# The stores of the experts' quads move from SyncE's DMA queue to ScalarE's

## What was changed

The store of a quad's results, with its two waits for the evictions, leaves SP's instruction stream. ScalarE issues it after its own half of the eviction, on its own DMA queue, where until now only the normed result tiles went. Sizes, buffers, semaphores and their counts stay as they are.

```diff
@@ SP
-                g0 = (c // 2) * GH
                 for i in range(QH):
-                    q = (c % 2) * QH + i
                     n = c * QH + i
-                    for b in range(2):
-                        sp.wait_ge(o_ok[b], ONE + n + 1)
-                    sp.dma_start(S["I"][g0:g0 + GH, 4 * q:4 * q + 4, :], out[n % NO][:]).then_inc(stored[n % NO], 16)
                     if n + NF < STEPS * QH:
                         load_weights(n + NF)
                     m = in_layers(c, i)
@@ ACT
+            def store_quad(c, i):
+                g0, q, n = (c // 2) * GH, (c % 2) * QH + i, c * QH + i
+                for b in range(2):
+                    act.wait_ge(o_ok[b], ONE + n + 1)
+                act.dma_start(S["I"][g0:g0 + GH, 4 * q:4 * q + 4, :], out[n % NO][:]).then_inc(stored[n % NO], 16)
+
             for c in range(STEPS):
...
                 for i in range(QH):
                     keep_out(act, nc.scalar.copy, 0, c * QH + i)
+                    store_quad(c, i)
                     m = in_layers(c, i)
                     if m is not None:
                         close(m)
```

## The program it belongs to

```python
grouped = x.reshape(B, g, t, d)                                  # g = 256 groups, t = 32
logits = jnp.einsum('bgtd,des->bgtes', grouped, controller) + tie
perm = (logits == jnp.max(logits, axis=-3, keepdims=True)).astype(x.dtype)
dispatched = jnp.einsum('bgtd,bgtes->bgesd', grouped, perm)
inner = jax.nn.relu(jnp.einsum('bgesd,desf->bgesf', dispatched, f1) + bias)
intermediate = jnp.einsum('bgesf,esfd->bgesd', inner, f2)
out = jnp.einsum('bgesd,bgtes->bgtd', intermediate, perm)
x = _layernorm(x + out.reshape(B, L, d), axis=-1)
```

## Baseline

| what | value |
|---|---|
| time, median of 3 runs | 2247.01 us (2243.77 to 2252.84) |
| the profiled execution's own time | 2249.36 us |
| its span | 2247.6 us |
| PE busy | 1907.3 us (85%) |
| DVE busy | 1406.1 us (63%) |
| ACT busy | 933.2 us (42%) |
| POOL busy | 512.2 us (23%) |
| bytes moved by DMA | 513.73 MB |

### One profiled run, no edit

One profiled execution on the slowest core, in us unless ns is written; L12 is line 12 of the kernel. 1 busy time (PEld: TensorE's weight loads), 2 busy tenths in 40 slices (PEclk: granted clock), 3 DMA queues, 4 the chain that ended last, 5 costly groups with the idle time before them and its releaser, 6 DMA issues. The chain is left out here.

```text
span 2247.6 us, 34871 instructions
## 1 busy us (share of the span) xinstructions
PE 1907.3 (85%) x12342; PEld 1292.9 (58%) x12342; DVE 1406.1 (63%) x2748; ACT 933.2 (42%) x1755; POOL 512.2 (23%) x410
## 2 busy tenths in 40 slices
PE   7999999999998798999979999995767676576444
PEld 6777777777776443444458888884636352352000
DVE  5877777787788454545558889884434353364343
ACT  4444544444444344454445555552323242242222
POOL 0100110001000044454445555550302020020000
PEclk9999999999999899999989999997878897697555
DMA  5233333423342577888767777765697999999999
GB/s 166 74 111 134 104 113 108 143 102 113 113 135 85 181 206 224 219 246 230 193 206 249 241 248 234 239 212 200 247 385 282 389 355 407 405 332 410 371 391 338
DMA packets 287297, 513.73 MB, mean 229 GB/s; under 512 B 26479, under 2 KB 105365, under 8 KB 278805
## 3 DMA queue, kind: packets, MB, share of 16 engines
q1 hardware_dynamic: 277909, 494.71, 65.3%
q10 hardware_dynamic: 9216, 16.78, 2.0%
HBM read 309.78 MB, written 201.62 MB: 228 GB/s over the span
## 5 line engine op out<-in xcount | busy, mean ns | idle before, releaser
L90 PE MATMUL p_pu<-p_xT_high,p_win_high 128*128 128x512 f32 (+1 forms) x816 | 329.6, 404 | 14.4 <-DVE p_win_low L85 12.1
L91 PE MATMUL p_pu<-p_xT_high,p_win_low 128*128 128x512 f32 (+1 forms) x816 | 313.2, 384 | 0.0
L92 PE MATMUL p_pu<-p_xT_low,p_win_high 128*128 128x512 f32 (+1 forms) x816 | 312.8, 383 | 0.0
L447 ACT ACTIVATE p_t<-p_pu,p_tbias,p_taps 128x512 f32<-128x512 f32 (+1 forms) x192 | 146.5, 763 | 358.3 <-PE p_pu L92 357.4
L564 DVE SCALAR_TENSOR_TENSOR p_t<-p_pu,p_taps,p_t 128x256 f32<-128x256 f32 (+1 forms) x384 | 208.5, 543 | 6.9
L85 POOL TENSOR_TENSOR p_xT_low<-p_xT,p_xT_high 128x2048 fp32r<-128x2048 f32 (+1 forms) x16 | 71.1, 4441 | 618.1 <-ACT p_xT_high L80 618.1
L849 POOL TENSOR_TENSOR q_y<-q_y 128x512 f32<-128x512 f32 x128 | 160.2, 1272 | 195.1 <-DVE q_y L870 195.1
L90 PEld LDWEIGHTS p_pu<-p_xT_high,p_win_high 128*128 128x128 f32 x816 | 155.0, 190 | 47.0 <-DVE p_xT_low L85 10.3
L92 PEld LDWEIGHTS p_pu<-p_xT_low,p_win_high 128*128 128x128 f32 x816 | 154.7, 190 | 32.8
L91 PEld LDWEIGHTS p_pu<-p_xT_high,p_win_low 128*128 128x128 f32 x816 | 155.1, 190 | 25.4
L1458 PE MATMUL e_pd<-e_taken,e_ff 128*32 128x128 f32 x2048 | 87.6, 326 | 94.4 <-DMA e_ff<-in_L_ffn_f 90.8
(11 more groups left out here) (135 smaller groups left out, 3800.3 us busy)
## 6 DMA issues: line engine op xcount, KB each, us to landing
s_I<-e_out SPq DMA_DIRECT2D x64, 1024.0 KB, 8.4
s_SV<-p_sout SPq DMA_DIRECT2D x128, 256.0 KB, 2.0
q_av<-s_SV SPq DMA_DIRECT2D x64, 512.0 KB, 4.4
s_Z<-q_z SPq DMA_DIRECT2D x128, 256.0 KB, 3.2
o_zin<-s_Z SPq DMA_DIRECT2D x64, 512.0 KB, 4.0
e_ff<-in_L_ffn_f SPq DMA_DIRECT2D x64, 512.0 KB, 9.2
e_inter<-s_I SPq DMA_DIRECT2D x32, 1024.0 KB, 12.7
e_taken<-s_I SPq DMA_DIRECT2D x32, 1024.0 KB, 11.8
```

The costliest lines, as they stand in the source:

```text
L90: pe.matmul(out, a[0], b[0], start=start, stop=False)
L91: pe.matmul(out, a[1], b[0], start=False, stop=False)
L92: return pe.matmul(out, a[0], b[1], start=False, stop=stop)
L447: nc.scalar.activation(t[r][m % 2][:, c], pu[(W + n) % 3][:, c], ACT.Identity, bias=tbias[:, w:w + 1], scale=taps[:, w, 2:3]).then_inc(t_o ...
```

## On the chip

New time over old: 0.9967, so close to no change.

Timed side by side on one chip, 16 runs each, the changed kernel takes 2241.32 us (median; 2236.49 to 2245.65) and the kernel before 2249.47 us (2243.77 to 2252.84). The ratio is 0.9967, with a 95% interval of 0.9959 to 0.9975: faster by 0.33%, some 7.4 us by the ratio (8.2 us between the medians), which is clear of noise and small. The 2247.01 us given above was the median of three runs. The profiled execution of the changed kernel took 2240.44 us, its span is 2238.6 us.

The account below looks back on a forecast made before the run. The prediction took the DMA engines to bound the experts' layers. It cut a possible 25 us to 4.5 us in the first stage and at most 1 or 2 in each other: about -8 us, 2239 us, range 2225 to 2257.

Parts of the forecast that it names:

- Bytes set the floor, so the chain's 25 us are not to be had: Experts' layers: loads leaving 1.6 us earlier could give 16 x 1.6 = 25 us, but full DMA engines leave about 8.
- The first stage gains 4.5 us: First layers stage of the experts: at the second stage's 391 GB/s it takes 64.5 us for 69.
- 1 or 2 us each in the second stage and in the two with combines: Second layers stage and the two with combines: at most 1 or 2 us each from fewer gaps and earlier stores.
- ACT's 64 issues cost nothing: ACT takes on 64 store issues of 0.32 us, 20 us in all, in time in which it waits for PE.
- The way to a slower kernel, stores that land later: Stores compete with loads and free buffers two to three us later: some 15 us, 2262 us; slower by over 0.5%: 0.15.

## Looking back

### Why the sum was right and its parts partly wrong

**The main cause.** The changed kernel is faster by 0.33% because, in the first two of the experts' four steps, SP, the engine that issues all loads, asks for the weights of quad n+4 (a quad is four experts' layers, 0.5 MiB of weights in and 1 MiB of results out) as soon as quad n's matmuls are done, and not after its evictions and behind its store. The DMA engines then run short less often: over 45 us of the layers of step 2 two profiles with the old code read 393 and 392 GB/s and two with the new 411 and 403 (in step 1 386 and 401, and 412 and 395), and the layers of steps 1 and 2 together went from 115.5 and 116.3 us to 110.1 and 110.8. With the change in steps 1 and 2 alone the kernel gained all of it (ratio 0.9968, 0.9957 to 0.998); in steps 3 and 4 alone, nothing (1.0001, 0.9991 to 1.0011). With only the order of store and load swapped on SP's own queue it gained 5.4 us (2.9 to 8.1) of 7.4. How much of the rest the second queue brings is open. TensorE's granted clock is not the cause: among executions at a mean clock of 0.914 or more the kernel before took 2246.2 us on average and the changed one 2240.1.

**"Bytes set the floor, so the chain's 25 us are not to be had": right for the full kernel.** The forecast had a chain that turns every four quads and could gain 16 x 1.6 us = 25 us, and cut it to 8 because the engines were 0.95 to 1.03 busy. The kernel gained 7.4 us. With half of each store left out (a third of a quad's bytes) the kernel before fell from 2248.08 to 2187.38 us. That less traffic would free the 25 us was not shown: with halved stores the change was worth 8 to 11 us. It saved 3.0 and 10.7 us in the layers of steps 1 and 2, as profiled, and none in steps 3 and 4, which were still full (share 1.03).

**"The first stage gains 4.5 us": of the right size, but not settled.** In the profiles of the two kernels its layers took 57.8 and 54.1 us, 3.7 less; another pair of profiles with the same old and new code in this stage read 56.4 and 55.5, 0.9 less. The term took the stage as 69 us at 365 GB/s, brought to the second stage's 391. But that window ran 10 us past the last eviction (1678.1 us), into the next dispatch; for the layers' own 57.8 us the same working gives 3.8. The rate after was 403 GB/s in the same window, above the 391. How many microseconds fall to which stage is known to about 2 us only: the first dispatch, which runs before any changed instruction has an effect, took from 39.4 to 41.5 us in the profiles of these kernels.

**"1 or 2 us each in the second stage and in the two with combines": the second gained (57.7 to 56.0 us in one pair of profiles, 59.9 to 55.3 in the other), the other two are wrong.** Gaps and late stores in SP's order were thought to cost something there as well. They didn't: with the change in these steps alone the kernel gained nothing. The DMA share of both stages was already 1.03 before, and with half of each store left out they fell from 92.0 and 92.3 us to 75.7 and 76.3, so bytes set them. What the change did there was to give the wait another name. SP's and the engines' waits between 1846 and 2087 us, before:

```profile
PE e_pd L1458 <- DMA e_ff<-in_L_ffn_f: 58.1, 22, 4.8
...
PE e_pc L1484 <- DMA e_take<-s_TAKE: 5.2, 7, 1.3
...
SPq L1345 <- PE e_pc L1484: 18.4, 6, 8.5
```

After:

```profile
PE e_pc L1479 <- DMA e_take<-s_TAKE: 45.3, 13, 8.6
...
PE e_pd L1453 <- DMA e_ff<-in_L_ffn_f: 29.2, 12, 5.5
...
SPq L1345 <- PE e_pc L1479: 56.3, 20, 9.6
```

PE waits 28.9 us less for weights (58.1 to 29.2) and 40.1 us more for the tiles of the combines (5.2 to 45.3); SP, freed of the evictions, stands at the next wait in its order, the combine that must free a tile's buffer (18.4 to 56.3 us). With the engines full (share 1.03), an earlier weight was a later tile. (The window is the same in both, though step 3 begins 9 us earlier after the change, so the two differences are rough.) The sum of 8 us came out although the 2 to 4 us that it had for steps 3 and 4 were not there: steps 1 and 2, with the dispatches between them, gave all of it. That part of the agreement is luck.

**"ACT's 64 issues cost nothing": nothing speaks against it.** Each issue takes 0.33 us after DVE's eviction. In the first layers stage ACT still waited 38.0 us for PE before its own evictions (47.1 before), so the issues fit into time in which it had nothing to do; and in steps 3 and 4, where ACT also works on the combines, the change alone made the kernel no slower (ratio 1.0001).

**The way to a slower kernel, stores that land later: it happened and cost nothing measurable.** Between 1622 and 1675 us a store took 9.3 us to land (median) for 6.7, just the two to three microseconds that were feared. Evictions did wait for a buffer (8.8 us of idle time in that stage), but the DMA engines stayed full (share 1.01), and the stage was not longer for it (54.1 us).

**Order or queue.** The forecast named the earlier request and the removal from behind the store together. Taken apart, the order alone had a ratio of 0.9976 (0.9964 to 0.9987), the second queue with the old wait 0.9985 (0.9973 to 0.9997). Both have an effect. Which is the larger isn't shown: the medians are 2244.1 and 2245.05 us, the intervals overlap, and over 45 us of each of the first two layers stages the order alone moved 402 and 406 GB/s and the queue alone 401 and 408 (386 and 393 before, 412 and 411 with both). What is clear is that the wait for the evictions counts with two queues as well: without it the ratio is 0.9967, with it 0.9985. The Trainium skill, "DMA: Bandwidth & Descriptors", section "Issuing engines are not separate DMA queues", says that DMAs of different issuing engines run on the same 16 engines, and that a second issuer saves only the sequencer's time to start them. The traces agree as to the rate: in 60 us windows of the stages with combines it is 398 to 411 GB/s with the quads' stores on SP's queue and 404 to 412 with them on ScalarE's. How much of the second queue's gain is time of SP's that it saved, no run here separates.

### What to carry to other kernels

Moving a store to another issuing engine changes two things, the queue and the order of what stays behind; look for the load that stood behind the store's wait, since swapping the two on the same queue was worth more than half of the gain here (5.4 of 7.4 us by the ratios). The earlier request paid here where the DMA rate showed dips (0.95 busy, slices at 182 to 266 GB/s among ones above 400), and not where the share was already 1.03. Sum the gain stage by stage, over the time from a stage's first to its last eviction, capped by the bytes at the best rate that the trace shows, and give a stage that is full zero, not "one or two". And compare the rates of two kernels in windows that start with the stage: a stretch fixed in time made the second queue look useless (382 GB/s for 378) because its stage began 1.4 us later.

### What the runs showed of the hardware

A full DMA path moved close to the same in every kernel with full stores: 398 to 412 GB/s in 60 us windows of the layers with combines, whichever queue carried the stores, and 411 GB/s over 53 us of the first layers stage. The Trainium skill, "DMA: Bandwidth & Descriptors", section "Specifications", gives about 358 GB/s as the limit of the memory for one core and 435 GB/s as the ceiling of the path to SBUF. This core alone held 411 GB/s, above the first figure, so the measurement decides; single slices of 1.3 us read up to 458, and no stretch of 40 us or more in these layers reaches 435 (the highest read is 417).

With the stores off the weights' queue their landing didn't get shorter: 10.3 us (median over the experts) for 9.2 before, in the faster kernel. They only left earlier. So the time from issue to landing was here no measure of what the change was worth.
